# Both gates of a GRU recurrence by ScalarE's logistic function, written into the operands of the scans

### What is the reference?

```python
def cell(h, x):
    gi = x @ W_ih + b_ih
    gh = h @ W_hh + b_hh
    i_r, i_z, i_n = jnp.split(gi, 3, axis=-1)
    h_r, h_z, h_n = jnp.split(gh, 3, axis=-1)
    r = jax.nn.sigmoid(i_r + h_r)
    z = jax.nn.sigmoid(i_z + h_z)
    n = jnp.tanh(i_n + r * h_n)
    h_new = (1.0 - z) * n + z * h
    return (h_new, h_new)
xs = jnp.swapaxes(inputs, 0, 1)          # inputs = x + attention(x, cond)
_, hs = jax.lax.scan(cell, initial_state, xs)
```

### What was edited?

The gate r was made as tanh of half the sum followed by 0.5 t + 0.5, both on ScalarE; it is now one activation with the logistic function. The gate z was tanh on ScalarE into a small tile, and 0.5 t + 0.5 on VectorE from there into the operand of the state's scan; it is now one activation with the logistic function, which writes the operand. The candidate stays tanh. On VectorE two waits ahead of the first candidate scan change places.

```diff
@@ -121,7 +121,6 @@
         znT = sb("znT", [P, 2, P])
         r_pair = sb("r_pair", [P, 16, 2])
         v_pair = sb("v_pair", [P, 16, 2])
-        t_z = sb("t_z", [P, 2, 8])
         z_trip = sb("z_trip", [P, 16, 3])
 
         with ExitStack() as attention_only:
@@ -156,8 +155,8 @@
             "s_done", "max_done", "exp_done", "pt_done", "ptev_dve", "ptev_act",
             "rexp_done", "rtr_done", "r_ready", "pv_done", "oT_ready", "ox_ready", "y_done", "x1_ready",
             "bias_ready", "seeds_clear", "hid_n_ready", "pairs_ready", "banks_open", "gi_done", "gi_evac", "seeded", "h_a", "h_b",
-            "r_sum", "zna_sum", "znb_sum", "rT_ready", "znaT_ready", "znbT_ready", "tr_done", "r_ready_gru", "va_done", "vb_done",
-            "tza_done", "tzb_done", "za_done", "zb_done", "na_done", "nb_done", "out_added", "rows_ps", "rows_ready")}
+            "r_sum", "zna_sum", "znb_sum", "rT_ready", "znaT_ready", "znbT_ready", "r_ready_gru", "va_done", "vb_done",
+            "za_done", "zb_done", "na_done", "nb_done", "out_added", "rows_ps", "rows_ready")}
 
         def step_banks(step):
             first = 3 * (step % 2)
@@ -614,15 +613,13 @@
                 m, u = divmod(step, BLK)
                 act.wait_ge(s["rT_ready"], step + 1)
                 nc.scalar.activation(r_pair[:, :, 1].rearrange("p (c b) -> p c b", b=B), rT[:].rearrange("p (c r) -> p c r", r=QD)[:, :, 0:B],
-                                     ACT.Tanh, scale=0.5).then_inc(s["tr_done"], 1)
-                act.wait_ge(s["tr_done"], step + 1)
-                nc.scalar.activation(r_pair[:, :, 1], r_pair[:, :, 1], ACT.Copy, bias=0.5,
-                                     scale=0.5).then_inc(s["r_ready_gru"], 1)
-                for half, names in ((0, ("znaT_ready", "tza_done", "va_done", "na_done")),
-                                    (1, ("znbT_ready", "tzb_done", "vb_done", "nb_done"))):
-                    transposed, tz_name, v_name, n_name = names
+                                     ACT.Sigmoid).then_inc(s["r_ready_gru"], 1)
+                for half, names in ((0, ("znaT_ready", "za_done", "va_done", "na_done")),
+                                    (1, ("znbT_ready", "zb_done", "vb_done", "nb_done"))):
+                    transposed, z_name, v_name, n_name = names
                     act.wait_ge(s[transposed], step + 1)
-                    nc.scalar.activation(t_z[:, half, :], znT[:, half, 0:16:2], ACT.Tanh, scale=0.5).then_inc(s[tz_name], 1)
+                    nc.scalar.activation(z_trip[:, 8 * half:8 * half + 8, 2], znT[:, half, 0:16:2],
+                                         ACT.Sigmoid).then_inc(s[z_name], 1)
                     act.wait_ge(s[v_name], step + 1)
                     nc.scalar.activation(elements(step, half).rearrange("p (e s) -> p e s", s=3)[:, :, 0:3:2],
                                          v_pair[:, 8 * half:8 * half + 8, 1].unsqueeze(2).broadcast_to([P, 8, 2]),
@@ -788,10 +785,6 @@
                         r_pair[:].rearrange("p e s -> p (e s)")[:, first:first + 16],
                         znT[:, half, 16:32], 0.0, ALU.mult, ALU.add)
 
-                def z_gate(half):
-                    return nc.vector.tensor_scalar(z_trip[:, 8 * half:8 * half + 8, 2], t_z[:, half, :], 0.5, 0.5,
-                                                   ALU.mult, ALU.add)
-
                 def new_state(half):
                     return nc.vector.tensor_tensor_scan(
                         next_elements(step, half), z_trip[:].rearrange("p e s -> p (e s)")[:, 24 * half:24 * half + 24],
@@ -802,11 +795,9 @@
 
                 dve.wait_ge(s["zna_sum"], step + 1)
                 transpose_zn(0, zna_bank).then_inc(s["znaT_ready"], 1)
+                dve.wait_ge(s["znaT_ready"], step + 1)
                 dve.wait_ge(s["r_ready_gru"], step + 1)
-                dve.wait_ge(s["znaT_ready"], step + 1)
                 candidate(0).then_inc(s["va_done"], 1)
-                dve.wait_ge(s["tza_done"], step + 1)
-                z_gate(0).then_inc(s["za_done"], 1)
                 dve.wait_ge(s["na_done"], step + 1)
                 dve.wait_ge(s["za_done"], step + 1)
                 new_state(0).then_inc(s["h_a"], 1)
@@ -815,8 +806,6 @@
                 transpose_zn(1, znb_bank).then_inc(s["znbT_ready"], 1)
                 dve.wait_ge(s["znbT_ready"], step + 1)
                 candidate(1).then_inc(s["vb_done"], 1)
-                dve.wait_ge(s["tzb_done"], step + 1)
-                z_gate(1).then_inc(s["zb_done"], 1)
                 dve.wait_ge(s["nb_done"], step + 1)
                 dve.wait_ge(s["zb_done"], step + 1)
                 new_state(1).then_inc(s["h_b"], 1)
```

### What does the profiler show before the change?

One profiled execution on the slowest core, in us unless ns is written; L12 is line 12 of the kernel. 1 busy time (PEld: TensorE's weight loads), 2 busy tenths in 40 slices (PEclk: granted clock), 3 DMA queues, 4 the chain that ended last, 5 costly groups with the idle time before them and its releaser, 6 DMA issues.

```text
span 2330.3 us, 131116 instructions
## 1 busy us (share of the span) xinstructions
PE 2215.0 (95%) x58384; PEld 1695.6 (73%) x58384; DVE 1418.2 (61%) x5488; ACT 1243.2 (53%) x5114; POOL 202.6 (9%) x223
## 2 busy tenths in 40 slices
PE   5999999999799999999999999999999999999988
PEld 3656656566478887878788887878788787878776
DVE  2665746656356666666666666666666666666665
ACT  2655746556145555555555555555555555555554
POOL 4314233142200000000000000000000000000000
PEclk9999999999899999999999999999999999999999
DMA  6000000000110000000000000000000000000000
GB/s 208 1 1 19 2 19 1 1 1 2 67 33 21 18 26 17 27 20 21 28 16 26 18 26 17 27 19 21 29 16 25 18 26 18 26 20 21 25 5 13
DMA packets 41093, 55.08 MB, mean 24 GB/s; under 512 B 9424, under 2 KB 34000, under 8 KB 40528
## 3 DMA queue, kind: packets, MB, share of 16 engines
q1 hardware_dynamic: 34112, 38.81, 5.4%
q0 software_dynamic: 1584, 7.73, 0.9%
q10 hardware_dynamic: 4832, 0.15, 0.1%
HBM read 29.90 MB, written 16.78 MB: 20 GB/s over the span
## 4 chain that ended last, share of the span: by engine, by line
PE 80%; DVE 7%; ACT 6%; issue 2%; POOL 2%; DMA 1%; POOLq 1%; ACTq 1%; SPq 0%; DVEq 0%
PE ps L458 53%; PE ps L305 8%; PE ps L444 7%; PE ps L356 5%; PE ps L379 4%; DVE rT L801 3%; PE ps L393 2%; PE ps L431 2%; DVE xb L796 2%; ACT r_pair L619 2%; ACT r_pair L616 2%; ACT xb L627 2%; DVE v_pair L786 2%; POOL qk_rs L285 1%; POOLq L62 1%
## 5 line engine op out<-in xcount | busy, mean ns | idle before, releaser
L458 PE MATMUL ps<-wqkv,xb 128*4 128x128 f32 x49152 | 1488.9, 273 | 53.9 <-DVE xb L796 41.2
L458 PEld LDWEIGHTS ps<-wqkv,xb 128*4 128x4 f32 x49152 | 1215.7, 87 | 339.1 <-DVE xb L796 313.8
L801 DVE STREAM_TRANSPOSE rT<-ps 128x128 f32<-128x128 f32 x512 | 162.0, 316 | 341.5 <-PE ps L458 341.5
L616 ACT ACTIVATE r_pair<-rT 128x16 f32<-128x16 f32 x512 | 112.3, 219 | 456.2 <-DVE rT L801 456.2
L781 DVE STREAM_TRANSPOSE znT<-ps 128x128 f32<-128x128 f32 x1024 | 312.2, 305 | 63.2 <-PE ps L458 1.1
L625 ACT ACTIVATE t_z<-znT 128x8 f32<-128x8 f32 x1024 | 214.6, 210 | 252.0 <-DVE znT L781 252.0
L796 DVE TENSOR_TENSOR_SCAN xb<-z_trip,xb 128x24 f32<-128x24 f32 x1024 | 212.9, 208 | 122.7 <-ACT xb L627 6.1
L627 ACT ACTIVATE xb<-v_pair 128x16 f32<-128x16 f32 x1024 | 222.8, 218 | 52.8 <-DVE v_pair L786 2.2
L786 DVE TENSOR_TENSOR_SCAN v_pair<-r_pair,znT 128x16 f32<-128x16 f32 x1024 | 195.9, 191 | 71.8 <-ACT r_pair L619 2.3
L444 PE MATMUL ps<-wih,x1T 128*32 128x256 f32 (+1 forms) x4096 | 231.3, 326 | 0.0
L584 ACT ACTIVATE probs<-ps,negmax 128x512 f32<-128x512 f32 x256 | 172.6, 685 | 68.6 <-DVE negmax L704 68.6
(11 more groups left out here) (77 smaller groups left out, 1106.3 us busy)
## 6 DMA issues: line engine op xcount, KB each, us to landing
gi_spill<-gi_image SPq DMA_DIRECT2D x64, 192.0 KB, 2.0
seeds<-gi_spill SPq DMA_DIRECT2D x228, 32.0 KB
seeds<-gi_spill SPq DMA_DIRECT2D x284, 16.0 KB
xb<-in_x SPq DMA_DIRECT2D x4, 1024.0 KB, 5.7
out<-xb SPq DMA_DIRECT2D x64, 64.0 KB, 2.2
wqkv<-in_L_cond_W_qkv SPq DMA_DIRECT2D x1, 3072.0 KB, 11.9
wih<-in_L_cond_W_ih POOLq DMA_DIRECT2D x1, 3072.0 KB, 16.2
wqkv<-in_L_cond_W_hh POOLq DMA_DIRECT2D x1, 3072.0 KB, 10.7
```

Source lines behind the costliest of these rows:

```text
L458: last = nc.tensor.matmul(ps[QD * j:QD * j + B, bank, 0:P], hist_flat[:, first:first + 3 * B - 2:3], weights, start=False, stop=False, ski ...
L801: nc.vector.transpose(rT[:], ps[:, r_bank, 0:P]).then_inc(s["rT_ready"], 1)
```

### How fast was the old version?

| | us |
|---|---|
| median of 3 runs (lowest to highest) | 2332.82 (2330.83 to 2335.31) |
| the profiled execution's own time | 2332.44 |
| its span | 2330.3 |
| busy: PE matmul / PE weight load | 2215.0 / 1695.6 |
| busy: DVE / ACT / POOL | 1418.2 / 1243.2 / 202.6 |

### What did the forecast say?

The prediction took the loop of one time step, about 3.26 us, 512 times, as the bound. About 0.11 us a step (r 0.06, z 0.04 to 0.05) makes 56 us, against a 1.3 us table load: 2277 us, range 2255 to 2304.

### Did it help?

Faster: a run takes 2.2% less time than it did.

| | before | after |
|---|---|---|
| median us (lowest to highest) | 2333.20 (2330.83 to 2335.31) | 2282.74 (2280.70 to 2284.67) |
| ratio, 95% interval | | 0.9782 (0.977 to 0.9794) |
| the profiled execution's span | 2330.3 | 2282.4 |
| median step of the recurrence | 3.25 | 3.14 |
| mean step | 3.270 | 3.175 |

The kernel became 50.5 us faster. A step is counted from the start of one transpose of r's sums to the next. 512 x 0.11 us, the difference of the median steps, is 56 us; 512 x 0.095 us, that of the means, is 49 us.

The account below looks back on a forecast made before the run.

Parts of the forecast that it names:

- That the loop of the step sets the time: Recurrence: one time step's loop of dependent operations, about 3.26 us, 512 times, bounds the kernel, so shortening it shortens the step.
- r is shortened by more than 0.2 us but gains 0.06 us: First candidate scan, half a: without r's affine pass it meets the transpose of z and n, gaining only 0.06 us.
- The prediction's 0.26 us for r's shortening: Gate r, half a: of 0.26 us only 0.06 is gained; the affine pass on ScalarE was 0.22 us.
- The 0.04 to 0.05 us put down to z's affine operation on VectorE: State scan, half b: starts 0.08 us behind the tanh; the extra 0.04 to 0.05 us was blamed on z's operation, uncertainly.
- The two terms taken as separate: One step's loop: 0.06 us from r in half a plus 0.04 to 0.05 us from z in half b, about 0.11 us.
- in half a z's operation was not the last to arrive: State scan, half a: z's affine operation on VectorE did not arrive last, so no z gain was counted there.
- the 31 that 512 x 0.06 makes: Whole recurrence: if the gap in half b stays, the gain is 31 us and the time about 2302 us.
- r's term: First candidate scan, half a: removing r's affine pass gains 0.06 us a step.
- One more table load of 1.3 us: ScalarE: one more load, 1.3 us, if the logistic function has a set of its own that also holds tanh.
- The rival, that logistic and tanh would reload tables four times a step: ScalarE: no shared table, adding up to 2,630 us, some 4,900 in all; strongest way to slower, which had chance 0.06.
- 512 times the gain of a plain step: Whole recurrence: about 0.11 us saved in each of 512 steps, 56 us in all.

### Why was the prediction right in its sum and where it was not?

The main cause: each of the 512 steps is one loop of dependent operations, and the change takes 0.11 us out of it (median step 3.25 to 3.14 us). That is 56 us, of which 50.5 us arrived, 2333.20 to 2282.74 us. Two waits in the loop became shorter: the candidate scan of half a no longer waits for the affine pass on r, and neither state scan waits for an operation of VectorE that makes z.

- **That the loop of the step sets the time: right.** 254 us of work left VectorE and ScalarE (164 and 90 us), and the time followed the loop instead. With an operation of z's size put back on VectorE, 1,024 times, and nobody waiting for it, the kernel took 2277.90 us, no longer than without.
- **r is shortened by more than 0.2 us but gains 0.06 us, since the first candidate scan then meets its other operand, the transpose of z and n: right.** That scan moved from 0.86 to 0.79 us behind the start of r's transpose, 0.07 us, and starts 0.03 us behind the end of the transpose of z and n, for which it now waits. r itself is ready 0.2 us before that transpose ends. (The prediction's 0.26 us for r's shortening is the 0.22 us of the affine pass and the 0.04 us from its end to the scan.) The new order of the two waits ahead of this scan is in every kernel with the short r and was not tried by itself; the candidate scan of half b, whose wait is unchanged, also starts 0.03 us behind its transpose.
- **The 0.04 to 0.05 us put down to z's affine operation on VectorE, since the state scan of half b started 0.08 us behind the candidate's tanh: right, and now shown.** With the z gate alone changed, that scan started at 2.26 instead of 2.30 us of the step, 0.03 us behind the tanh, and the kernel took 2309.31 us, 25 us less. The cost is the wait, not the work: with both gates changed and an operation of z's size put back for which nobody waits, the kernel took 2277.90 us; with the state scans waiting for the end of that operation it took 2321.31 us.
- **The two terms taken as separate: wrong, though the sum hid it.** The prediction said that in half a z's operation was not the last to arrive. That held before only, because r was late, and by 0.02 to 0.03 us: the state scan started 0.30 us behind the start of z's operation, where 0.28 us is what it takes in every kernel in which the scan waits for it (medians). With r alone changed, the kernel took 2320.31 us, 14 us less instead of the 31 that 512 x 0.06 makes: the tanh of half a came earlier, z's operation became the last, and the state scan gained 0.02 instead of 0.07 us. With the z of half a changed as well it took 2295.18 us. So most of r's term comes only where z's operation is gone from half a too. The whole change does both; that the sum came out in spite of this step was luck.
- **One more table load of 1.3 us: the load came, its cost did not.** The trace shows a second load of 1283 ns ahead of the first logistic function, inside 2.8 us in which ScalarE had nothing else to do, and none after it. (The forecast of 2277 us did not hold the 1.3 us either: 2332.8 - 56 is 2276.8.) The rival, that logistic and tanh would reload tables four times a step, did not happen. The Trainium skill, "ScalarE: Activation LUTs", section "Table sets: the hidden batching unit", lists tanh within the set whose anchor is the sigmoid; the trace agrees, with one load for 1,536 logistic and 1,024 tanh activations.
- **512 times the gain of a plain step: too much, by 6 us.** Forecast were 2277 us, measured 2282.74. The median step shrank by the forecast 0.11 us, the mean only by 0.095: steps over 0.03 us longer than the median went from 26 (8.3 us) to 72 (16.6 us). In 31 of the 72, TensorE's weight loads pause without waiting for anything that the profile names, 30 times and 10.6 us between 660 and 2270 us where there were 2 and 0.5 us before. All of these pauses, 77 between 660 and 2270 us over the kernel before, the changed one and five variants, stand at the same place in every 256 of TensorE's instructions, 256 being what one 16 KB packet of its instruction queue holds (117,504 instructions in 459 packets), and end 1.2 to 1.6 us behind the end of a packet. That points to TensorE waiting for its instructions; no run changed their supply, so it is not shown. The kernel with the extra operation that nobody awaits has the same median step but 40 long ones and 21 pauses (6.3 us), and was about 5 us faster.

### What carries over to other kernels?

Ask of each operand of a join when it arrives, and ask it again after the change: an operand that was early can become the last one as soon as the other is early, so what two shortenings are worth together is not the sum of each alone (here 14 and 25 us alone, 50.5 together). To tell an operation's work from the wait for it, put the operation back beside the path, once unawaited and once awaited. And price a loop by its median step, but expect a little less: long steps of another kind can become more frequent when the step gets shorter (72 instead of 26 here). They need not: with r and only the z of half a changed, at a median step of 3.19 us, there were 19. Where an engine pauses for no reason that the profile names, look at which instruction of its list the pauses stand, and when its instruction packets landed.

### What did the runs show of the hardware?

- A VectorE operation that waits for the result of the VectorE operation just ahead of it started 0.11 us behind that one's recorded end when it was this small affine operation (0.28 us behind its start), while it started 0.03 us behind the end of a ScalarE activation, and 0.03 us behind a VectorE transpose. Nobody waiting, 0.17 us of VectorE work fitted in under ScalarE's tanh for nothing; with the wait it cost 0.05 us of step in each half, 43 us over the run. The Trainium skill, "VectorE: DVE Perf Modes", section "Rules for kernel authors", advises for chained operations to minimize their count and not the semaphores. In this loop the measurement differs: 1,024 more operations for which nobody waits cost nothing, and the semaphores on them, signalled and awaited, cost 43 us.
- A logistic activation took 219 ns (r) and 214 ns (z) where tanh took 219 and 210 ns, with z's result written at a stride of three: the function and the stride changed next to nothing.
- TensorE's weight loads paused without a named reason 2 times (0.5 us) between 660 and 2270 us at a median step of 3.25 us and 30 times (10.6 us) at 3.14 us, always ahead of the 194th or 195th of each 256 instructions, 1.2 to 1.6 us behind the end of a 16 KB instruction packet. In the recurrence that instruction started 2.33 us behind the end of the packet (median) in the kernel before, 1.91 us in the changed one.
